# The beginning of a one-core SSM and mixture-of-experts kernel: another order of group 0's work, the first routing weights by another path

**Trace summary.** The page is one execution under the profiler, slowest core; times in us unless marked ns, Lnnn a source line. Parts: engine busy times, 40 slices in busy tenths (PEclk is TensorE's granted clock), DMA queues, the critical chain, the costliest instruction groups (busy, mean ns, idle before and its releaser), DMA issues.

```text
span 449.6 us, 9498 instructions
## 1 busy us (share of the span) xinstructions
PE 439.6 (98%) x2156; PEld 353.6 (79%) x2156; DVE 378.7 (84%) x1151; ACT 367.8 (82%) x739; POOL 371.3 (83%) x300
## 2 busy tenths in 40 slices
PE   8988999999999999999999999999999999999997
PEld 7776778877887778877887878877887878878885
DVE  6899868999889998999889988999889976846444
ACT  2748389878997889788987889788987889788884
POOL 2687487988889797988889797988889798879994
PEclk8899999999999999999999999999999999999999
DMA  7790497469662966559662966459662996389840
GB/s 177 167 280 3 118 237 187 127 164 221 172 184 81 248 175 186 140 151 234 171 179 72 252 183 184 137 136 245 175 180 70 234 249 182 99 191 240 227 127 23
DMA packets 45577, 76.50 MB, mean 170 GB/s; under 512 B 14560, under 2 KB 29168, under 8 KB 45552
## 3 DMA queue, kind: packets, MB, share of 16 engines
q1 hardware_dynamic: 42464, 75.36, 64.9%
q10 hardware_dynamic: 3088, 0.86, 0.9%
HBM read 73.05 MB, written 3.15 MB: 169 GB/s over the span
## 4 chain that ended last, share of the span: by engine, by line
PE 86%; DMA 4%; SPq 4%; DVE 2%; POOL 1%; ACT 1%; issue 1%; DVEq 0%
PE down_ps L1680 13%; PE down_ps L1686 13%; PE down_ps L1681 13%; PE up_ps L1666 12%; PE up_ps L1670 12%; PE up_ps L1667 12%; PE T_ps L1508 2%; DMA stage<-in_L_ffn_W_down 2%; DMA cw_b<-cw_d 1%; PE Q_ps L1588 1%; PE T_ps L1534 1%; POOL up_lo L410 1%; PE Q_ps L1574 1%; SPq L307 1%; DMA bias_sb<-in_L_ffn_expert_biases 1%; DMA cw_d<-cw_T 1%
## 5 line engine op out<-in xcount | busy, mean ns | idle before, releaser
L458 POOL TENSOR_TENSOR g_lo<-g_ring,g_hi 128x512 fp32r<-128x512 f32 x254 | 327.4, 1316 | 49.9 <-ACT g_hi L590 47.9
L1052 DVE TENSOR_TENSOR g_ring<-up_ps,cw_b 128x512 f32<-128x512 f32 x249 | 163.8, 683 | 44.2 <-ACT up_ps L578 25.9
L590 ACT CAST g_hi<-g_ring 128x512 fp32r<-128x512 f32 x256 | 157.1, 614 | 25.8 <-PE down_ps L1686 12.0
L578 ACT ACTIVATE up_ps<-up_ps 128x512 f32<-128x512 f32 x249 | 145.7, 585 | 1.7
L1680 PE MATMUL down_ps<-g_hi,down_lo 128*128 128x512 f32 x256 | 105.6, 413 | 0.0
L1686 PE MATMUL down_ps<-g_lo,down_hi 128*128 128x512 f32 x256 | 101.2, 395 | 0.0
L1681 PE MATMUL down_ps<-g_hi,down_hi 128*128 128x512 f32 x256 | 101.0, 395 | 0.0
L1666 PE MATMUL up_ps<-h_hi,up_lo 128*128 128x512 f32 x249 | 98.7, 396 | 1.0 <-DVE g_ring L1052 0.7
L1670 PE MATMUL up_ps<-h_lo,up_hi 128*128 128x512 f32 x249 | 98.2, 394 | 0.0
L1667 PE MATMUL up_ps<-h_hi,up_hi 128*128 128x512 f32 x249 | 98.1, 394 | 0.0
L1666 PEld LDWEIGHTS up_ps<-h_hi,up_lo 128*128 128x128 f32 x249 | 46.9, 188 | 14.1 <-DVE g_ring L1052 2.5
(11 more groups left out here) (311 smaller groups left out, 525.7 us busy)
## 6 DMA issues: line engine op xcount, KB each, us to landing
cw_b<-cw_d SPq DMA_DIRECT2D x250, 256.0 KB, 4.2
stage<-in_L_ffn_W_down SPq DMA_DIRECT2D x4, 512.0 KB, 7.0
x_sb<-in_L_attn_x SPq DMA_DIRECT2D x7, 256.0 KB, 4.4
out<-out_sb SPq DMA_DIRECT2D x7, 256.0 KB, 3.9
stage<-in_L_ffn_W_up SPq DMA_DIRECT2D x6, 256.0 KB, 4.9
cw_d<-cw_T SPq DMA_DIRECT2D x15, 64.0 KB, 2.1
stage<-in_L_ffn_W_up ACTq DMA_DIRECT2D x2, 256.0 KB, 6.7
cw_b<-cw_d SPq DMA_DIRECT2D x4, 128.0 KB, 2.9
```

Source lines behind the costliest of these rows:

```text
L458: nc.gpsimd.tensor_tensor(g_lo[:, half_slot(ch)], g_ring[:, place_of(ch)], g_hi[:, half_slot(ch)].bitcast(fp32), ALU.subtract).then_inc(lo ...
L578: nc.scalar.activation(up_ps[slot(ch)][:], up_ps[slot(ch)][:], ACT.Silu).then_inc(s_done, 1)
L590: nc.scalar.copy(g_hi[:, half_slot(ch)], g_ring[:, place_of(ch)]).then_inc(hi_done, 1)
L1052: nc.vector.tensor_tensor(g_ring[:, place_of(ch)], up_ps[slot(ch)][:], cw_b[:, q % SLOTS, place * GT:(place + 1) * GT], ALU.mult).then_inc ...
```

**Old kernel.**

| | kernel before |
|---|---|
| median of 3 runs | 452.29 us |
| profiled execution, its own time | 451.39 us |
| span of the profiled execution | 449.6 us |
| TensorE matmul, busy | 439.6 us (98%) |
| VectorE, busy | 378.7 us (84%) |
| ScalarE, busy | 367.8 us (82%) |
| GpSimd, busy | 371.3 us (83%) |
| mean granted TensorE clock | 0.992 of full speed |

**Reference program.**

```python
h = layernorm(x) * (1 + ca) + sa
Delta = softplus(h @ Wd.T + bd)                  # one per token
dA = exp(A * Delta); dB = (dA - 1) / (A + EPS) * B_t
Ct = shifted cumprod(dA); s = cumsum(dB / (Ct + EPS))
x = x + ga * ((Ct * Ct * s) @ Wo.T + bo)
h = layernorm(x) * (1 + cb) + sb
aff = h @ centroids.T
idx = top_k(aff + expert_biases, 8)
w = sigmoid(aff[idx]); w = w / (sum(w) + 1e-8)   # cw: (tokens, 64), zero elsewhere
shared = silu(h @ Ws_up) @ Ws_down
y[e] = silu(h @ W_up[e]) @ W_down[e]
x = x + gb * (shared + sum_e cw[:, e] * y[e])
```

**Modification.**

- TensorE makes 10 idle transposes in place of 18 ahead of `spread(0)`, and the two pulses ahead of `route(0)` go.
- VectorE's statistics of group 2 are done half ahead of group 0's scan and half behind it; group 0's residual, its statistics and its aggregates follow each other directly, and group 1's decay work goes behind them, part of it behind the router and between the first `weigh` calls.
- The first router: the masks for the top 8 and three products with them go from VectorE to GpSimd, one product (`fT`) to ScalarE.
- Chunks 1 to 8 get their weights by TensorE: 1 and 4 by the matmuls of before, the other six from a copy of the column that ScalarE widens to 128x128 per tile and TensorE transposes.
- Eight chunks' up matmuls run ahead of the weights, and chunks 9 to 12 follow between the spreads, ahead of the first matmul down.
- The loads of the down weights are queued between those of later groups' tokens, and some splits of them come later.
- In the first turn some of group 1's and group 2's steps stand at later chunk numbers.

```diff
-    FIRST = 2
-    EARLY_UP = 7
+    FIRST = 4
+    DIRECT = (1, 4)
+    EARLY_UP = 8
...
-        BUSY = (12, 8, 3, 18, 2, 6, 4, 4, 4, 6, 5, 3, 4)
+        BUSY = (12, 8, 3, 10, 2, 6, 4, 4, 4, 6, 5, 3, 4)
...
@@ SyncE: loads @@
-            for k in range(3, G):
-                sync.dma_start(x_sb[:, k], x_v[k]).then_inc(x_in[k], 16)
-            for k in range(NP):
+            load_down(0)
+            for k in range(3, 6):
+                sync.dma_start(x_sb[:, k], x_v[k]).then_inc(x_in[k], 16)
+            load_down(1)
+            for k in range(6, G):
+                sync.dma_start(x_sb[:, k], x_v[k]).then_inc(x_in[k], 16)
+            for k in range(2, NP):
+                load_down(k)
...
@@ GpSimd @@
             for k in range(NP + 1):
+                if k == NP:
+                    add_bias(0)
                 pool.wait_ge(w_hi, k + 2)
...
+            def masks(g):
+                above, sign, chosen = y_sb, s_sum, dA
+                pool.wait_ge(az_done, g + 1)
+                nc.gpsimd.tensor_scalar(of_state(above), aff[:], 0.0, None, ALU.is_ge).then_inc(pool_own, 1)
+                pool.wait_ge(pool_own, own())
+                nc.gpsimd.tensor_scalar(sign[:], above[:], -2.0, 1.0, ALU.mult, ALU.add).then_inc(pool_own, 1)
+                pool.wait_ge(chosen_done, g + 1)
+                nc.gpsimd.tensor_scalar(of_state(chosen), left[:], LOWEST, None, ALU.is_equal).then_inc(pool_own, 1)
+                own()
+                pool.wait_ge(pool_own, own())
+                nc.gpsimd.tensor_tensor(sign[:], sign[:], chosen[:], ALU.mult).then_inc(pool_own, 1)
+                nc.gpsimd.tensor_tensor(above[:], above[:], chosen[:], ALU.mult).then_inc(num_done, 1)
+                pool.wait_ge(pool_own, own())
+                pool.wait_ge(q_done, g + 1)
+                nc.gpsimd.tensor_tensor(sign[:], sign[:], fT[:, 0:S], ALU.mult).then_inc(num_done, 1)
 
-            add_bias(0)
-            for k in range(2):
-                split_down(k)
+            split_down(0)
             pool.wait_ge(xn2_half, 2)
-            split_down(2)
+            split_down(1)
             pool.wait_ge(h2hi_done, 1)
             nc.gpsimd.tensor_tensor(h2_lo[:], h2T[:], h2_hi[:].bitcast(fp32), ALU.subtract).then_inc(h2lo_done, 1)
-            for k in range(3, NP):
-                split_down(k)
+            masks(0)
+            split_down(2)
             add_bias(1)
+            split_down(3)
...
@@ ScalarE @@
-            split_down(2)
             normalise_first(ln2_done, ln2, xn2, xn2_done)
             act.wait_ge(xn2_ps, 1)
             modulate_first(h2T, T_ps, CB, SB, h2_done)
             act.wait_ge(h2_half, 1)
             hand_over_tokens(0)
+            split_down(2)
             act.wait_ge(aff_read, 1)
             router(0, up_ps[3])
-            split_down(3)
+            act.wait_ge(sz_done, 1)
+            nc.scalar.activation(fT[:, 0:S], sz[:].rearrange("p t e -> p (t e)"), ACT.Copy, scale=-EULER).then_inc(q_done, 1)
             silu_part(0, 0)
             shared_hi(0)
-            for ch in range(1, EARLY_UP + 1):
+            def widen(ch):
+                if ch in DIRECT:
+                    return
+                act.wait_ge(cw_done, 1)
+                need(act, first_ps, ch - 2)
+                nc.scalar.copy(wide[ch % 2].rearrange("p t (h f) -> p t h f", h=2),
+                               cw[:, :, :, ch - 1:ch].broadcast_to([P, TL, 2, F])).then_inc(wide_done, 1)
+            for ch in range(1, EARLY_UP):
                 silu_first(ch)
+            act.wait_ge(num_done, 2)
+            widen(1)
+            silu_first(EARLY_UP)
+            widen(2)
+            widen(3)
+            split_down(NP - 1)
             hand_over_weights(0, up_ps[3])
-            store_half(0, 1)
-            for ch in range(1, PARTS + 1):
-                hi_part(0, ch)
+            hi_part(0, 1)
+            widen(4)
+            hi_part(0, 2)
             silu_part(0, EARLY_UP + 1)
-            for ch in range(PARTS + 1, PARTS + TURN):
-                hi_part(0, ch)
+            hi_part(0, 3)
+            widen(5)
             silu_part(0, EARLY_UP + 2)
+            hi_part(0, 4)
+            widen(6)
+            hi_part(0, 5)
+            if FIRST * PAIR > 6:
+                widen(7)
...
@@ VectorE @@
             dve.wait_ge(x_in[2], 16)
-            moments1_a(2)
+            statistics(2, 0, TL // 2)
             decay_and_next_step_size()
-            dve.wait_ge(y_done, 1)
-            decay_a(1, down_ps)
+            second = statistics(2, TL // 2, TL)
+            dve.wait_ge(delta_ps, 2)
+            dve.wait_ge(b_done, 2)
+            mark(nc.vector.tensor_scalar(rest, rest, A2[:, 0:1], V_LEAST, ALU.mult, ALU.max))
             residual1(0)
-            decay_rest(1)
-            moments2_a(0)
-            mark(nc.vector.tensor_scalar(p_sb[:], V1, EXP2_C[5], EXP2_C[4], ALU.mult, ALU.add))
+            dve.wait_ge(sum_read, 2)
+            nc.vector.memset(pad[:], 0.0)
+            for t in range(TL):
+                last = nc.vector.bn_stats(stats[:, t], x_sb[:, 0, t])
+            mark(last)
             beat()
+            after(second)
+            for t in range(TL):
+                last = nc.vector.bn_aggr(mv1[:, t], stats1[:, t])
+            mark(last)
             moments2_b(0)
-            moments1_b(2)
             settle()
-            mark(nc.vector.tensor_tensor(p_sb[:], p_sb[:], V1, ALU.mult))
             ln_mark[0] = ln2_mark[0] = chain["n"]
...
-            decay_c2(1)
-            decay_d1(1)
-            router_top(0)
...
-            router_scale(0)
+            settle()
+            link(nc.vector.tensor_scalar(p_sb[:], rest, EXP2_C[5], EXP2_C[4], ALU.mult, ALU.add))
+            link(nc.vector.tensor_tensor(p_sb[:], p_sb[:], rest, ALU.mult))
+            mark(nc.vector.scalar_tensor_tensor(p_sb[:], p_sb[:], EXP2_C[3], rest, ALU.add, ALU.mult))
+            first_router()
             shared_lo(0)
...
@@ VectorE: end of first_router @@
+                link(nc.vector.scalar_tensor_tensor(by_expert(V1), by_expert(up_ps[3][:, 0:TL * E]), 1.0, sz[:], ALU.add, ALU.add))
+                link(nc.vector.scalar_tensor_tensor(by_expert(V2), sz[:], -EULER, by_expert(V1), ALU.mult, ALU.add))
+                mark(nc.vector.reciprocal(V_ps[:, S:S + S // 2], V_ps[:, S:S + S // 2]))
+                mark(nc.vector.reciprocal(V_ps[:, S + S // 2:2 * S], V_ps[:, S + S // 2:2 * S]))
+                dve.wait_ge(num_done, 2)
+                link(nc.vector.tensor_tensor(V2, V2, s_sum[:], ALU.mult))
+                link(nc.vector.tensor_tensor(ez[:], by_expert(V2), of_state(y_sb), ALU.add))
+                mark(nc.vector.tensor_reduce(wsum, ez[:], AX.X, ALU.add))
+                router_scale(0)
...
@@ TensorE @@
-            def spread_first(ch, bank):
+            def spread_first(ch):
+                bank = T_ps if ch % 2 == 0 else Q_ps
+                need(pe, g_done, ch - 2)
+                if ch in DIRECT:
+                    pe.wait_ge(cw_done, 1)
+                else:
+                    pe.wait_ge(wide_done, widened(ch))
                 for t in range(TL):
+                    if ch not in DIRECT:
+                        last = nc.tensor.transpose(bank[:, t * P:(t + 1) * P], wide[ch % 2][:, t], ident[:])
+                        continue
                     for h in range(2):
                         last = nc.tensor.matmul(bank[h * F:(h + 1) * F, t * P:(t + 1) * P],
                                                 cw[:, t, h, ch - 1:ch].broadcast_to([P, F]), ident[:], start=True, stop=True)
...
             for ch in range(4, EARLY_UP + 1):
                 up(0, ch)
-            for i in range(18, 20):
-                pulse(i, BUSY[12], Q_ps)
-            pe.wait_ge(cw_done, 1)
-            pe.wait_ge(s_done, chunks(0, RING))
+            spread_first(1)
+            up(0, EARLY_UP + 1)
+            pe.wait_ge(shared_lo_done, 1)
+            spread_first(2)
+            up(0, EARLY_UP + 2)
+            pe.wait_ge(s_done, chunks(0, EARLY_UP))
             route(0, up_ps[3])
-            spread_first(1, Q_ps)
-            pe.wait_ge(shared_lo_done, 1)
-            spread_first(2, T_ps)
-            pe.wait_ge(g_done, 1)
-            spread_first(3, Q_ps)
+            spread_first(3)
+            up(0, EARLY_UP + 3)
+            spread_first(4)
             pe.wait_ge(cwT_done, 1)
-            up(0, EARLY_UP + 1)
-            pe.wait_ge(g_done, 2)
-            spread_first(4, T_ps)
+            up(0, EARLY_UP + 4)
...
-            pe.wait_ge(dw_lo, NP)
             pe.wait_ge(rate_read, 1)
             for j in range(TURN):
                 down(0, j)
-            turn(0)
+                if 5 + j <= FIRST * PAIR:
+                    spread_first(5 + j)
+            turn(0, PE_TURN0, PE_AHEAD0)
```

(113 more changed lines are left out.)

82 lines of the change are left out of this document (32 added, 50 removed).

**Predicted.** TensorE, waiting for nothing from about 61 us on, was taken to bound the kernel by its work left then; 2.0 + 2.6 - 0.9 - 0.3 = 3.4 us saved gave 448.9 us, range 446.6 to 451.6 us.

**Outcome.** Run time went down by 0.74%.

The changed kernel takes 449.44 us (median of 9 runs, 448.38 to 450.55), the kernel before 452.31 us in its 9 runs beside them: the ratio is 0.9926, with a 95% interval of 0.9911 to 0.9941. That is 2.9 us less by the medians and 3.3 us (2.7 to 4.0) by the ratio. The profiled execution took 449.65 us (span 447.8), that of before 451.39 us, which is 0.9 us under its own median; so the two traces differ by only 1.8 us.

What follows compares the result with a forecast made beforehand.

Steps and rivals of the forecast that it cites:

- The tokens reach the chunks 2.0 us earlier: Ahead of group 0's chunks: three decay pieces off VectorE's path 1.2 us, fewer idle transposes about 0.75, half the statistics 0.3.
- The router gets 0.3 us shorter: VectorE's router loses two passes, though GpSimd's masks may end after the reciprocals: 0.3 us, mattering only through TensorE's filled waits.
- 2.6 of 3.3 us lost time are filled: TensorE behind the first up matmul: pulses and weights wait 1.43 us, chunk waits about 1.0 and 0.9; early up matmuls fill 2.6.
- 0.9 us more of spreading: TensorE's spreads: two by matmuls at 0.95 us and six by transposes at about half, 4.7 us in place of 3.8.
- 0.3 us for late low parts: ScalarE's six widening copies and GpSimd's masks before its last two down-weight splits make TensorE wait for first low parts: 0.3 us.
- The way to the other side: GpSimd delays the first down matmuls and ScalarE lags; first chunks wait 0.4 us each, near 453.5 us; slower given 0.08.

**Why the prediction came true, and where a step of it did not.**

The prediction of 448.9 us met a median of 449.44 us. Its sum was 2.0 us for an earlier start, 2.6 us for waits filled on TensorE, less 0.9 us for more spreading and 0.3 us for late low parts. The terms did not fall out that way, and that the total came out so near is in part luck: the traces give 2.4 us for the start and nothing for the rest (a loss of 0.2 us). The other 0.7 us between these 2.2 and the 2.9 us of the medians is located by no trace; the profiled execution of the kernel before was 0.9 us under its own median.

**The main cause: group 0's tokens reach the chunks 2.4 us earlier, and TensorE then does not run into weights that are still being loaded, so that the earlier start is kept.** The first routed up matmul moved from 39.37 to 36.98 us; from it to the same matmul of group 1 the kernel took 56.02 us before and 56.18 after. Neither half alone brought a gain that stands out of the noise. With only the TensorE part undone (weights of chunks 5 and up by loads, seven early up matmuls, pulses) the kernel took 452.75 us, at most 0.5 us less than before by its interval; with only the earlier start undone it took 452.44 us, at most 1.3 us less. The kernel before took 452.31 and the one with both 449.44 us. That the loaded weights are the reason is shown for a part: with the weights of chunks 5 and 6 alone given back to TensorE, 1.3 of these 3.3 us came back. The other 2.0 us belong to chunks 7 and 8, the cheaper spreads, the early up matmuls and the pulses together.

**"The tokens reach the chunks 2.0 us earlier": right, 2.4 us.** Its parts hold too. With 18 idle transposes in place of 10 ahead of the first spread of the step sizes the time rose by 1.0 us; they run mostly at the low clock (0.50 until 14 us, 0.67 on average from 14 to 16 us) and VectorE waits behind them, 0.92 us in the kernel before. With VectorE's old order around the residual the time rose by 1.9 us, of which the trace gives 1.0 us to the stretch between the scan and the first up matmul. VectorE itself was 2.8 us ahead at the second norm; 0.4 us of that went where ScalarE was still copying.

**"The router gets 0.3 us shorter": wrong in sign.** From the read of the affinities to the finished weights it went from 7.68 to 8.16 us, since VectorE waited 1.14 us for GpSimd's last mask product. The prediction named that race and still counted on a shorter router. With the masks back on VectorE the router took 7.68 us and the kernel 449.34 us, so the step is worth little: 0.1 us by the medians, 0.4 us by the trace.

**"2.6 of 3.3 us lost time are filled": this is the step that failed.** Filling one wait only brought the next one nearer. By the starts of the matmuls, TensorE's stretch behind the first up matmul lost 2.9 us before (not 3.3) and 2.8 us after. After the change the eighth chunk's up matmuls end at 42.7 us and TensorE stands for 1.2 us until the weights come; 1.4 us are lost there. The rest goes in waits for three copies of the weights that ScalarE widens, and ahead of three of group 1's and 2's steps. The prediction took the waits of the old schedule and subtracted them, without putting the new schedule's own waits in their place.

**What the sum lacked is the price of an earlier start without the TensorE part.** It took for granted that what is gained at the start is still there at the end. With the TensorE part undone and the start early, TensorE arrived before the eighth chunk was weighted: the loads of the weights held VectorE for 0.42 and 0.72 us, two multiplies took 1.76 and 1.51 us in place of 0.68, and a reciprocal of 0.95 us stood in between. TensorE waited 2.69 us, its granted clock then fell to 0.50, and the stretch took 59.21 us in place of 56.18. With chunks 5 and 6 by TensorE as well, that wait and the low clock were gone and the kernel took 451.46 in place of 452.75 us. So the TensorE part is worth 3.3 us beside the early start and little or nothing without it. The forecast had given it 1.4 us (2.6 less 0.9 less 0.3) for waits of the old kernel, which is another quantity: the sum came near although what this part does, it had not seen.

**"0.9 us more of spreading": 0.3 us.** A chunk by four transposes takes 0.35 to 0.38 us, not half of 0.95, so eight chunks took 4.25 us against 3.93 for four. **"0.3 us for late low parts":** GpSimd's first low part of a weighted product came at 49.10 us, 0.1 us earlier than before, and none of TensorE's waits is put down to it. The way to the other side, 0.4 us of waiting for each of the first chunks, did not come about: three chunks waited 0.2 us each for their widened copies.

**What to carry to other kernels.**

When the start of a pipelined stage is brought forward, look at what its first items wait for besides their own predecessor, here weights by a store and a load: an earlier start and a faster supply can each be worth next to nothing and together 3 us. A wait that is filled is only a gain if the schedule behind it is played through to the point where the bounding engine no longer waits at all; compare the distance between two fixed instructions of that engine before and after, not the list of its waits. Undo each half alone before giving a gain to either, and list what the undone half still keeps of the change.

**What the runs showed of the hardware.**

- VectorE's multiply of 128x512 took 0.68 us with one operand in PSUM, also while GpSimd worked. With both operands in SBUF it took 0.67 us in a run in which GpSimd was idle at that moment (busy 0.23 of 2 us), but 1.76 and 1.51 us, and 0.98 us in the kernel before, when a GpSimd pass over SBUF tiles was already running. Each of these three ended 0.54 to 0.55 us behind the end of that GpSimd pass (53.14 and 52.59 us, 56.94 and 56.40, 58.30 and 57.75), so its length is set by how much of the pass was left. By the Trainium skill, "SBUF — State Buffer", section "Who interferes with whom", a VectorE instruction with two SBUF inputs contends with a GpSimd instruction that reads SBUF and one of them blocks; the traces agree. Spreading into PSUM took this away as well, which the prediction had not counted.
- After a wait of 2.69 us (the TensorE part undone) TensorE's granted clock was 0.50 (60 to 62 us), its lower level of 1.2 GHz, and matmuls started 0.43 us apart. After the wait of 1.20 us in the changed kernel it stayed at 1.00. By the Trainium skill, "TensorE: Matmul & The Clock Gate", section "What's actually happening", the clock has just these two levels and is set by how busy the engine has been; the traces agree.
- The waits alone do not tell whether the clock falls. With VectorE's old order TensorE was busy 5.76 of the 7 us from 30 to 37 us and waited 0.73 us just ahead of the first up matmuls; the clock stayed at 1.00. With 18 idle transposes besides, it was again busy 5.76 of 7 us and waited the same 0.73 us, and the clock was at 0.67 on average from 37 to 42 us, with matmuls 0.43 us apart.
- In the profiled run with 18 idle transposes the granted clock is recorded as 1.00 between 10 and 18 us, yet the transposes took 3.95 us, longer than the 3.66 us of before at a recorded 0.50 to 0.67. For the beginning of a run the recorded clock should be checked against the length of the matmuls. How long the slow phase of the beginning lasts differs from run to run: the clock was at 1.00 from 16 us on in the changed kernel and only from 18 us on with VectorE's old order, where the scan's result came 1.0 us later than the edit's own 0.4 us explain. A single profile is therefore too coarse to weigh the halves of a change of 3 us, and medians were used.
